# A two-layer graph attention kernel: index work woven into the node pass, the backward z pass written out turn by turn, head sums moved behind the row

**Profile.** How to read it: one execution, slowest core, us unless ns; L and a number is a source line. 1 busy time by engine, 2 the same in 40 slices (tenths; PEclk the granted TensorE clock), 3 DMA queues, 4 the chain that set the end, 5 groups by cost and what they waited for, 6 DMA issues and landing times.

```text
span 2343.0 us, 38489 instructions
## 1 busy us (share of the span) xinstructions
PE 1416.5 (60%) x9908; PEld 1125.4 (48%) x10005; DVE 1483.8 (63%) x5420; ACT 887.9 (38%) x2170; POOL 1631.1 (70%) x1606
## 2 busy tenths in 40 slices
PE   4776466676769999899951000068454455477873
PEld 1333355565546656656530000068454455477873
DVE  7999856676738888888885555545333323356564
ACT  0000698888956666666620000022111111122221
POOL 7770377777457777777725777637777777777777
PEclk9999787888879999999975555577666666677776
DMA  6110399999865656556523444323222222223331
GB/s 216 26 26 1 106 319 313 318 309 312 287 191 174 172 164 171 169 171 174 168 90 105 115 120 114 99 95 112 58 76 77 76 58 77 76 91 109 108 109 52
DMA packets 187162, 328.27 MB, mean 140 GB/s; under 512 B 42289, under 2 KB 60497, under 8 KB 186916
## 3 DMA queue, kind: packets, MB, share of 16 engines
q1 hardware_dynamic: 136214, 264.02, 32.6%
q0 software_dynamic: 50560, 62.84, 12.6%
q10 hardware_dynamic: 270, 0.00, 0.0%
HBM read 155.85 MB, written 180.03 MB: 143 GB/s over the span
## 4 chain that ended last, share of the span: by engine, by line
POOL 44%; issue 28%; DVE 10%; DMA 8%; SPq 4%; ACT 3%; PE 2%; DVEq 1%; POOLq 0%
POOL RING L537 26%; POOL out L541 17%; DMA out<-BIG 6%; DVE RING L833 3%; ACT BIG L1302 3%; DVE RING L835 2%; SPq L359 2%; DMA BIG<-in_x 1%; DVE stats L905 1%; SPq L367 1%; DVE stats L894 1%; POOLq L541 0%; SPq L396 0%; ACT BIG L1315 0%; DVE BIG L979 0%
## 5 line engine op out<-in xcount | busy, mean ns | idle before, releaser
L537 POOL DMA_INDIRECT RING<-in_x,dsti x392 | 396.2, 1011 | 209.4 <-issue 122.2
L541 POOL DMA_INDIRECT out<-BIG,sca_i x392 | 414.7, 1058 | 159.8 <-issue 119.1
L537 POOL DMA_INDIRECT RING<-table,src_i x392 | 408.9, 1043 | 162.4 <-issue 119.2
L537 POOL DMA_INDIRECT RING<-table,zi x392 | 394.6, 1007 | 119.5 <-issue 119.5
L1682 PE MATMUL pW<-ident,RING 128*128 128x128 f32 x392 | 118.9, 402 | 553.5 <-issue 553.5
L1302 ACT ACTIVATE BIG<-BIG,nmr,rstd 128x64 f32<-128x64 f32 x784 | 265.0, 430 | 275.1 <-DVE nmd L969 275.1
L1682 PEld LDWEIGHTS pW<-ident,RING 128*128 128x128 f32 x392 | 95.1, 298 | 555.7 <-issue 555.5
L1350 ACT ACTIVATE BIG<-pW,zb 128x512 f32<-128x512 f32 x98 | 67.3, 687 | 620.5 <-PE pW L1684 594.7
L1274 DVE TENSOR_TENSOR BIG<-BIG 128x512 f32<-128x512 f32 x49 | 33.9, 692 | 270.0 <-DMA out<-BIG,sca_i 269.1
L1473 PE MATMUL pT<-ident,BIG 128*64 128x128 f32 x1568 | 124.6, 309 | 123.9 <-ACT BIG L1302 123.9
L1526 PE MATMUL pY<-RING 128*128 128x392 bf16 x784 | 149.3, 335 | 53.4 <-DVE RING L835 53.4
(11 more groups left out here) (321 smaller groups left out, 3481.1 us busy)
## 6 DMA issues: line engine op xcount, KB each, us to landing
table<-BIG SPq DMA_DIRECT2D x97, 516.0 KB, 4.0
BIG<-xd_all SPq DMA_DIRECT2D x98, 256.0 KB
st_all<-ST SPq DMA_DIRECT2D x98, 256.0 KB, 2.1
BIG<-in_x SPq DMA_DIRECT2D x97, 256.0 KB
out<-BIG SPq DMA_DIRECT2D x97, 256.0 KB
xd_all<-RING SPq DMA_DIRECT2D x49, 256.0 KB, 5.1
el_all<-EL SPq DMA_DIRECT2D x49, 256.0 KB
table<-BIG SPq DMA_DIRECT2D x49, 256.0 KB
```

The costliest lines, as they stand in the source:

```text
L537: pool.indirect_dma_start(out=to, out_offset=None, in_=rows_of, in_offset=bass.IndirectOffsetOnAxis(ap=index, axis=0)).then_inc(signal, 16)
L541: pool.indirect_dma_start(out=rows_of, out_offset=bass.IndirectOffsetOnAxis(ap=index, axis=0), in_=frm, in_offset=None, bounds_check=limit ...
```

**Starting point.**

| | before |
|---|---|
| time, median of 3 (lowest to highest) | 2337.32 us (2336.82 to 2339.76) |
| time of the profiled execution | 2344.75 us |
| span of its profile | 2343.0 us |
| POOL (GpSimd) busy | 1631.1 us, 70% |
| DVE (VectorE) busy | 1483.8 us, 63% |
| PE busy | 1416.5 us, 60% |
| ACT busy | 887.9 us, 38% |
| share of the chain of work that ended last: POOL / issue / DVE / DMA | 44% / 28% / 10% / 8% |

**Computes.**

```python
h = jnp.maximum(_layernorm(x), 0.0)
# _gatv2, called twice, with the loop edges appended to src_a, dst_a, ea_a:
xl = x @ W + b
m = _leaky(xl[src] + xl[dst] + eattr @ We)
logits = m @ att
mx = jax.ops.segment_max(logits, dst, num_segments=n_nodes)
e = jnp.exp(logits - mx[dst])
denom = jax.ops.segment_sum(e, dst, num_segments=n_nodes)
alpha = e / denom[dst]
out = jax.ops.segment_sum(xl[src] * alpha[:, None], dst, num_segments=n_nodes) + bias
# result: x + second layer's out
```

**Change tried.** Three things change. First, the index work becomes a generator, `runs_of_equal_dst`, of which three steps are woven into each round of the node pass from the fourth round on (what is left over is done behind the pass). Second, the 49 turns of `turn2` on VectorE are written out; before, the first five were, and 44 ran in a hardware loop of four turns a round whose waits compare with register values. Third, in both seams the sums over the head run (`head_sums`) move from ahead of the row's work on VectorE to behind it.

```diff
+            def runs_of_equal_dst():
+
+                dve.wait_ge(s["pool_filled"], 17)
+                yield
+                link(dve, "setup", dve.tensor_tensor(same[:, 0:C], dext[:, 1:C + 1], dext[:, 0:C], ALU.is_equal))
+                yield
...
+                link(dve, "setup", dve.memset(same[:, 0:1], 0.0), s["index_ready"], 1)
+                yield
...
+                link(dve, "setup", dve.reciprocal(rcnt[:, :], cnt[:, :]))
+                yield
+                link(dve, "setup", dve.tensor_scalar(lastm[:, :], notlast[:, :], -1.0, 1.0, ALU.mult, ALU.add))
+                yield
...
+                link(dve, "setup", dve.tensor_scalar(sm[:, 12:13], sm[:, 0:1], 1.0, -FAR, ALU.subtract, ALU.mult), s["index_ready"], 1)
+
+            runs = runs_of_equal_dst()
             weave(dst_stats(0))
             for j in range(J):
                 node_stats(j)
                 chains = [norm_chain(j)]
                 if j + 1 < J:
                     chains += [dst_stats(j + 1)]
+                if j >= 3:
+                    chains += [islice(runs, 3)]
                 weave(chain(*(out_dense(k) for k in range(max(0, 2 * j - 4), 2 * j - 2))), *chains)
-
-
-            dve.wait_ge(s["pool_filled"], 17)
-            link(dve, "setup", dve.tensor_tensor(same[:, 0:C], dext[:, 1:C + 1], dext[:, 0:C], ALU.is_equal))
...
-            link(dve, "setup", dve.reciprocal(rcnt[:, :], cnt[:, :]))
+            weave(runs)
+
             for k in range(2 * J - 4, U):
                 weave(out_dense(k))
...
-            def runs():
-
-                link(dve, "setup", dve.tensor_scalar(lastm[:, :], notlast[:, :], -1.0, 1.0, ALU.mult, ALU.add))
...
             turns(dve, -2, 6, U - 2, turn, 4)
-            for k in range(U - 2, U):
-                turn(k, k % 4)
-            runs()
-            for k in range(U, U + 2):
+            for k in range(U - 2, U + 2):
                 turn(k, k % 4)
...
                 link(dve, "seam", dve.tensor_copy(sm[:, 14:15], m_all[:, C:C + 1]))
                 dve.sem_inc(s["tails_ready"], 1)
+
+            def head_sums(layer):
 
                 link(dve, "seam", dve.tensor_tensor(tmpc[:, :], hend[:, :], m_all[:, 1:C + 1], ALU.mult))
...
                 dve.sem_inc(s["row_exps_asked"], 1)
+                head_sums(layer)
                 if layer == 0:
                     dve.wait_ge(s["node_in"], 16 * 3)
...
-            turns(dve, 0, 5, U, turn2, 4)
+            for k in range(U):
+                turn2(k, k % 4)
```

More of the change, by code:

```diff
@@ L1 @@
 from contextlib import ExitStack
-from itertools import chain
+from itertools import chain, islice
 import concourse.bass as bass
@@ L983, in out_dense @@
                 yield
+            def runs_of_equal_dst():
[3 more added lines that the diff above has]
+                yield
+                link(dve, "setup", dve.tensor_tensor(notlast[:, :], dext[:, 1:C + 1], dext[:, 2:C + 2], ALU.is_equal))
+                yield
+                link(dve, "setup", dve.tensor_scalar(eq0[:, :], dext[:, 1:C + 1], dext[:, 1:2], None, ALU.is_equal))
+                yield
+                link(dve, "setup", dve.tensor_copy(sm[:, 0:1], same[:, 0:1]))
+                yield
+                link(dve, "setup", dve.tensor_copy(sm[:, 1:2], eq0[:, C - 1:C]))
+                yield
+                link(dve, "setup", dve.memset(same[:, 0:1], 0.0), s["index_ready"], 1)
+                yield
+                link(dve, "setup", dve.tensor_scalar(far[:, :], same[:, 0:C], 1.0, -FAR, ALU.subtract, ALU.mult))
+                yield
+                link(dve, "setup", dve.tensor_tensor_scan(cnt[:, :], same[:, 0:C], ones[:, 0:1].to_broadcast([P, C]), 0.0,
+                                                          ALU.mult, ALU.add))
+                yield
+                link(dve, "setup", dve.reciprocal(rcnt[:, :], cnt[:, :]))
+                yield
+                link(dve, "setup", dve.tensor_scalar(lastm[:, :], notlast[:, :], -1.0, 1.0, ALU.mult, ALU.add))
+                yield
+                link(dve, "setup", dve.tensor_scalar(tmpd[:, :], eq0[:, :], sm[:, 0:1], None, ALU.mult))
+                yield
+                link(dve, "setup", dve.tensor_scalar(tmpc[:, :], same[:, 1:C + 1], -1.0, 1.0, ALU.mult, ALU.add))
+                yield
+                link(dve, "setup", dve.tensor_scalar(tmpd[:, :], tmpd[:, :], -1.0, 1.0, ALU.mult, ALU.add))
+                yield
+                link(dve, "setup", dve.tensor_tensor(hend[:, :], eq0[:, :], tmpc[:, :], ALU.mult))
+                yield
+                link(dve, "setup", dve.tensor_tensor(tmpd[:, :], tmpd[:, :], lastm[:, :], ALU.mult))
+                yield
+                link(dve, "setup", dve.scalar_tensor_tensor(out=tmpd[:, :], in0=dext[:, 1:C + 1], scalar=SKIP,
+                                                            in1=tmpd[:, :], op0=ALU.subtract, op1=ALU.mult))
+                yield
+                link(dve, "setup", dve.tensor_scalar(sca_i[:, :], tmpd[:, :], SKIP, None, ALU.add))
+                dve.wait_ge(s["iotas"], 3)
+                yield
+                link(dve, "setup", dve.tensor_tensor(tmpc[:, :], hend[:, :], iota_c[:, :], ALU.mult))
+                yield
+                link(dve, "setup", dve.tensor_reduce(sm[:, 2:3], tmpc[:, :], AX_X, ALU.add))
+                yield
+                link(dve, "setup", dve.tensor_tensor(tmpc[:, :], hend[:, :], lastm[:, :], ALU.mult))
+                yield
+                link(dve, "setup", dve.tensor_reduce(sm[:, 3:4], tmpc[:, :], AX_X, ALU.add))
+                yield
+                link(dve, "setup", dve.tensor_copy(smi[:, 5:6], sm[:, 2:3]))
+                yield
+                link(dve, "setup", dve.tensor_scalar(smi[:, 0:1], smi[:, 5:6], 3, None, ALU.logical_shift_right))
+                yield
+                link(dve, "setup", dve.tensor_copy(sm[:, 4:5], smi[:, 0:1]))
+                yield
+                link(dve, "setup", dve.scalar_tensor_tensor(out=sm[:, 5:6], in0=sm[:, 4:5], scalar=-float(T),
+                                                            in1=sm[:, 2:3], op0=ALU.mult, op1=ALU.add))
+                yield
+                link(dve, "setup", dve.tensor_scalar(mask8[:, :], iota_c[:, 0:T], sm[:, 5:6], None, ALU.is_equal))
+                yield
+                link(dve, "setup", dve.scalar_tensor_tensor(out=sm[:, 6:7], in0=sm[:, 4:5], scalar=float(P),
+                                                            in1=iota_p[:, :], op0=ALU.mult, op1=ALU.add))
+                yield
+                link(dve, "setup", dve.tensor_copy(smi[:, 0:1], sm[:, 6:7]))
+                yield
+                link(dve, "setup", dve.scalar_tensor_tensor(out=sm[:, 7:8], in0=iota_p[:, :], scalar=float(C),
+                                                            in1=sm[:, 2:3], op0=ALU.mult, op1=ALU.add))
+                yield
+                link(dve, "setup", dve.tensor_tensor(sm[:, 8:9], sm[:, 3:4], sm[:, 0:1], ALU.mult))
+                yield
+                link(dve, "setup", dve.scalar_tensor_tensor(out=sm[:, 9:10], in0=dext[:, 1:2], scalar=SKIP,
+                                                            in1=sm[:, 8:9], op0=ALU.subtract, op1=ALU.mult))
+                yield
+                link(dve, "setup", dve.tensor_scalar(smi[:, 2:3], sm[:, 9:10], SKIP, None, ALU.add))
+                yield
+                link(dve, "setup", dve.tensor_scalar(sm[:, 7:8], sm[:, 7:8], float(D), float(ZW), ALU.mult, ALU.add))
+                yield
+                link(dve, "setup", dve.tensor_scalar(sm[:, 15:16], iota_p[:, :], float(D), float(WORDS), ALU.mult, ALU.add))
+                yield
+                link(dve, "setup", dve.scalar_tensor_tensor(out=sm[:, 9:10], in0=sm[:, 7:8], scalar=sm[:, 15:16],
+                                                            in1=sm[:, 8:9], op0=ALU.subtract, op1=ALU.mult))
+                yield
+                link(dve, "setup", dve.tensor_tensor(smi[:, 3:4], sm[:, 9:10], sm[:, 15:16], ALU.add))
+                yield
+                link(dve, "setup", dve.tensor_tensor(sm[:, 10:11], sm[:, 0:1], sm[:, 1:2], ALU.mult))
+                yield
+                link(dve, "setup", dve.tensor_scalar(sm[:, 11:12], sm[:, 10:11], 1.0, -FAR, ALU.subtract, ALU.mult))
+                yield
+                link(dve, "setup", dve.tensor_scalar(sm[:, 12:13], sm[:, 0:1], 1.0, -FAR, ALU.subtract, ALU.mult), s["index_ready"], 1)
```

**Effect.** The edit saved 1.3% of the run time.

| | before | changed |
|---|---|---|
| time, median of 4 (lowest to highest) | 2338.54 us (2336.82 to 2345.13) | 2309.67 us (2302.27 to 2314.87) |
| ratio to before, 95% interval | | 0.9869 (0.9834 to 0.9904) |
| span of the profile | 2343.0 us | 2300.5 us |
| POOL / DVE busy | 1631.1 / 1483.8 us | 1621.5 / 1483.6 us |

The kernel became faster by 1.3%, some 30 us, where 46 us were forecast. Two later comparisons of the same two kernels gave the ratios 0.9816 (0.9797 to 0.9835) and 0.9841 (0.9817 to 0.9864), that is 43 and 37 us.

A forecast was written before the change was run, and what follows sets the result against it. From the seam to the end GpSimd was taken to bound the kernel. 2337.3 - 40.7 (wait) - 9 (index work) + 1 (transposes) + 3 (node pass) = 2291.6 us; predicted 2291.5 us, range 2283 to 2301 us.

The forecast's parts named there:

- The main cause: Backward pass of layer 2: written-out turns take 3.48 instead of 5.74 us, ending GpSimd's 40.7 us wait before the first scatter.
- The rival of the forecast: Backward pass: SyncE's looped z loads and stores hold turns at 5.7 us; node pass takes 14 us; 2343 us, chance 0.02.
- The first step that failed: Ahead of layer 2's first scatter: GpSimd's whole 40.7 us wait for VectorE comes off the time.
- The second step that failed: Node pass: VectorE's 112.8 us of load waits swallow most of about 14 us of index work; 3 us added.

**Why the prediction was right in direction and wrong in size.**

**The main cause, as forecast.** The change makes the kernel faster because the backward z pass, written out, takes 3.48 us a turn instead of 5.74 us in the loop, ends long before GpSimd's fetches, and so GpSimd no longer stands 40.7 us ahead of its first scatter. With that part alone the kernel took 2311.76 us, 35 us less than before in the same comparison (2347.08 us). The last instruction of the pass starts at 1415.3 us and started at 1524.1 us before. The rival of the forecast, that the loads and stores of z, still issued from a loop, would hold the written-out turns at 5.7 us, did not come true. The loop's loss is not work: the instructions are as long in both forms (0.28 us each), and what goes is the 0.24 us between two of them. In the loop before:

```profile
1276.95 0.28 DVE L1250 SCALAR_TENSOR_TENSOR BIG<-BIG,notlast 128x64 f32<-128x64 f32 x1 [0.25 <-DVE BIG L1250]
1277.47 0.28 DVE L1250 SCALAR_TENSOR_TENSOR BIG<-BIG,notlast 128x64 f32<-128x64 f32 x1 [0.24 <-DVE BIG L1250]
```

VectorE's own queue ran a register instruction for this line 308 times in the loop, and has none in the written-out form. It fills 57 ns of such a gap; the loop also raises a semaphore in each gap, in 21 ns, and what fills the rest is not shown:

```profile
L1250 DVEq FUSED_REGOPS  x308: 57/57/64, 1270.6 to 1523.4; - x154
```

**The first step that failed: the whole 40.7 us were counted as gain.** The forecast took GpSimd's one long wait off the time in full, and held the 208 fetches that GpSimd issues ahead of it at the length they had beside the slow loop. They do not keep it. Fetches from the start of the pass to 1416 us, before and changed (count, busy us, mean ns, idle time):

```profile
L537 POOL DMA_INDIRECT RING<-table,zi x132 | 126.3, 957 | 40.2 <-issue 40.2
```

```profile
L537 POOL DMA_INDIRECT RING<-table,zi x133 | 132.9, 999 | 40.5 <-issue 40.5
```

Behind the pass, from 1416 to 1510 us, VectorE now works on layer 2 beside the fetches, and they grow from 952 to 1036 ns:

```profile
L537 POOL DMA_INDIRECT RING<-table,zi x75 | 71.4, 952 | 22.9 <-issue 22.9
```

```profile
L537 POOL DMA_INDIRECT RING<-table,zi x71 | 73.5, 1036 | 21.6 <-issue 21.6
```

That is 133 x 42 ns = 5.6 us and 71 x 84 ns = 6.0 us, together 12 of the 40.7 us. From the first fetch to the first scatter the stage became 29 us shorter. Behind it another 4 to 7 us were gained, which the forecast did not have: from 1560 to 1960 us a scatter took 979 ns on average instead of 1024 ns, for a reason that was not tried. Together the term of 40.7 us measured 32 to 36 us. With the pass written out and nothing else changed, the fetches up to 1416 us took 998 ns, so the other two parts of the change are not the reason.

Nor is the memory traffic enough to explain it: it rose beside the pass (from 1250 to 1410 us, 122 GB/s before and 174 GB/s in the changed kernel), but from 1416 to 1510 us, where the fetches grew most, it fell from 117 to 89 GB/s. What lengthens a gather shows in the edge turns of the kernel before:

```profile
804.86 0.75 DVE L1066 SCALAR_TENSOR_TENSOR BIG<-pW,zb,BIG 128x512 f32<-128x512 f32 x1 [0.51 <-ACT BIG L1360]
805.17 0.94 POOL L537 DMA_INDIRECT RING<-table,src_i  x1 [0.30 <-issue]
...
813.14 0.69 DVE L1053 TENSOR_TENSOR BIG<-BIG 128x512 f32<-128x512 f32 x1
813.58 1.07 POOL L537 DMA_INDIRECT RING<-table,src_i  x1 [0.30 <-issue]
```

The first gather starts while VectorE has 0.44 us left of an instruction that reads one of its two tensors from PSUM (`pW`), and takes 0.94 us. The second starts with only 0.25 us left of one that reads both from SBUF, and takes 1.07 us. It is so throughout: from 680 to 1520 us, of the gathers that started with at least 0.25 us of such an instruction left, the 45 beside line 1066 took 0.94 to 0.95 us and the 26 beside line 1053 took 1.06 to 1.08 us. All instructions of the backward pass read both tensors from SBUF.

The Trainium skill says in "GPSIMD Engine Reference", section "Key points", that GpSimd shares its SBUF interfaces with VectorE and that VectorE instructions with two SBUF inputs contend with it. The trace agrees: 0.94 us beside one SBUF input, 1.07 us beside two, and fetches longer by 42 ns on average where VectorE runs such instructions (those of the backward pass) without a gap.

**The second step that failed: that VectorE's waits for loads swallow most of the index work in the node pass.** Three microseconds were allowed for the node pass, and it became 8 us longer on average (6 to 11 us from one profile to another): the first gather of rows by source, which follows the node pass, moved from 659.0 to 669.3 us, and to between 666.7 and 668.1 us in three more profiles with the weave; without it, in three other profiles, it stood at 657.9, 660.6 and 661.1 us. VectorE's waits for loads shrank only from 112.8 to 107.2 us. The index work is also more than the 14 us that were forecast: in the trace of before it is the 10.0 us ahead of the last two turns and 6.3 us behind the node pass, from 638.50 to 644.79 us:

```profile
638.50 0.57 DVE L995 TENSOR_TENSOR same<-dext 128x392 f32<-128x392 f32 x1
...
642.19 2.60 DVE L1004 RECIPROCAL rcnt<-cnt 128x392 f32<-128x392 f32 x1
```

The timeline of DVE in one round of the changed node pass shows why:

```profile
338.78 4.15 DVE L905 BATCH_NORM_STATS2 stats<-BIG 128x6 f32<-128x64 f32 x32 [5.80 <-DMA BIG<-in_x]
342.84 0.68 DVE L979 TENSOR_TENSOR BIG<-BIG 128x512 f32<-128x512 f32 x1
...
344.03 2.58 DVE L1006 RECIPROCAL rcnt<-cnt 128x392 f32<-128x392 f32 x1
346.65 0.69 DVE L979 TENSOR_TENSOR BIG<-BIG 128x512 f32<-128x512 f32 x1
347.26 0.20 DVE L933 SCALAR_TENSOR_TENSOR lnb<-lnb 128x48 f32<-128x48 f32 x1
...
347.70 0.34 DVE L1008 TENSOR_SCALAR lastm<-notlast 128x392 f32<-128x392 f32 x1
...
348.95 0.40 DVE L1010 TENSOR_SCALAR tmpd<-eq,sm 128x392 f32<-128x392 f32 x1
...
352.81 0.17 DVE L969 TENSOR_TENSOR nmd<-lnb,rsd 128x16 f32<-128x16 f32 x1
```

The wait of 5.80 us lies ahead of the statistics; the three woven steps lie behind it, inside the chain that ends in `nmd`, and hold that chain up by 2.58 + 0.34 + 0.40 us, most of it one reciprocal. ScalarE, which normalises the rows, waits for just that. Its rounds in the changed kernel:

```profile
332.75 5.42 ACT L1345 ACTIVATE BIG<-BIG,nmr,rstd 128x64 f32<-128x64 f32 x16 [0.53 <-DVE nmd L969]
353.02 5.41 ACT L1345 ACTIVATE BIG<-BIG,nmr,rstd 128x64 f32<-128x64 f32 x16 [5.59 <-DVE nmd L969]
```

and the same two before:

```profile
330.96 5.42 ACT L1302 ACTIVATE BIG<-BIG,nmr,rstd 128x64 f32<-128x64 f32 x16 [0.47 <-DVE nmd L969]
347.04 5.41 ACT L1302 ACTIVATE BIG<-BIG,nmr,rstd 128x64 f32<-128x64 f32 x16 [1.11 <-DVE nmd L969]
```

The round took 20.3 us instead of 16.1 us. ScalarE's rounds in this profile run behind those of before by 1.8 us ahead of this round, by 6.0 us behind it, and by 10.5 us at 456 us, when only small steps of the index work are left; the last round is behind by 10.4 us, so the delay came with the large steps. The loads and stores of the pass hang on this chain, so the memory queues also ran emptier: from 330 to 430 us, DMA moved 293 GB/s, before 314 GB/s. A wait is room for other work only if the other work is issued ahead of it in the queue. With the index work taken out of the rounds and put in one piece behind the node pass, the first gather by source was back at 657.9 us and the last edge turns stayed 10 us shorter. That kernel took 2302.9 us, where the changed one of the same comparison took 2303.8 us: in its profile the gathers by source took 10 us longer, so the gain shows in the stage and, beside a profile of the changed kernel with equally long gathers, in the span (9.4 us less), but not in the time.

**What held.** The index work saved 10.0 us ahead of the last two edge turns (9 us were forecast): the wait for the last state store went from 33.1 to 23.1 us. Behind the row, the head sums no longer cover TensorE's transposes; the timeline of the changed seam shows the new wait of 0.95 us, and the stage became 0.7 to 0.8 us longer (1 us was forecast):

```profile
1217.38 0.55 DVE L1211 COPY row<-pW 1x384 f32<-1x384 f32 x1 [0.95 <-PE pW L1693]
```

**The sum.** In two profiles whose gathers by source took equally long, the spans differ by 35.0 us: about 32 us from the written-out pass, 10 us from the index work's old place, 7.5 us back in the node pass, 0.7 us in the seam, 1 us from the gathers. The forecast was 46 us; 8 to 9 us of the shortfall are the longer fetches, less what was gained behind them, 4 to 5 us are the node pass, and some 2 us went the other way. The rest of what the first comparison lacked, 30 us against 35, lies within the spread from one execution to the next: the gathers by source took 521 to 522 us in some profiles and 529 to 532 us in others, in the changed kernel both, before itself took 2338.5, 2347.1 and 2346.9 us in the three comparisons, and these gave 30, 43 and 37 us. The rows of the forecast came from an execution of 2344.75 us, 7 us above the median that its sum starts from. Why an execution has the one or the other length was not settled; three of four profiles with the woven index work had the short one and none of four without, so part of what the weave costs in the node pass may come back there. The range, 18 us wide, left no room for that spread beside an error in the terms.

**What to carry to other kernels.**

When a wait goes because its other side became faster, price what the waiting engine did beside that other side anew: here GpSimd's fetches took longer beside a VectorE that worked without gaps on operands in SBUF, and 12 of 40.7 us went that way. Work woven into a chain fills a wait only if it stands ahead of it in the engine's queue; behind it, it delays whoever waits for the chain, so look at what follows the wait, and keep a long instruction (here a reciprocal of 2.6 us) out of it. A hardware loop whose steps each wait for a register's value can cost nearly as much between its instructions as they last, here 0.24 us beside 0.28 us.

**What the runs showed of the hardware.**

A loop step with a wait on a register's value left VectorE 0.24 us idle between two instructions of 0.28 us; written out, a whole turn of nine instructions had one gap of 0.22 us.

VectorE's reciprocal of 128x392 f32 took 2.60 us, an operation with one tensor of that size and two constants (`lastm`) 0.36 us.

GpSimd's gather instruction took 0.94 us alone or beside a VectorE instruction with one operand in PSUM, and more where it began beside a long one with both operands in SBUF. In one turn of the edge turns before, VectorE and GpSimd side by side:

```profile
810.50 0.94 POOL L537 DMA_INDIRECT RING<-table,src_i  x1 [0.30 <-issue]
811.44 1.07 DVE L718 TENSOR_TENSOR BIG<-ST,fin 128x512 f32<-128x512 f32 x1
811.75 1.53 POOL L537 DMA_INDIRECT RING<-table,src_i  x1 [0.30 <-issue]
```

and in the changed kernel, where the gather begins 0.71 us behind the same VectorE instruction instead of 0.31 us:

```profile
810.57 1.07 DVE L718 TENSOR_TENSOR BIG<-ST,fin 128x512 f32<-128x512 f32 x1
811.28 1.12 POOL L537 DMA_INDIRECT RING<-table,src_i  x1 [0.30 <-issue]
```

Both gathers end 0.76 to 0.77 us behind the end of that VectorE instruction, so the length of a gather goes with where it meets VectorE's turn. Eight gathers and one turn of VectorE have the same period, about 10.7 us, so such a position can last over many turns; that this makes the two lengths of the stage, 521 and 530 us, is likely but was not shown.
